# One block for the tail of a decoder layer: output projection, LayerNorm, gate and up, RMSNorm and down projection, pipelined over pairs of row tiles

## The chip, the cores and the metric

The kernel runs on one core of one Trainium2 chip. The metric is the device time of one execution in microseconds. The core has a matrix engine (TensorE, PE in the profile, with its weight loads as PEld), a vector engine (VectorE, DVE), an activation engine (ScalarE, ACT), GpSimd (POOL), and SyncE (SP), which here only issues DMAs. Each engine runs its own instructions in order; semaphores order them against each other.

## The reference, cut to what matters

A decoder layer: causal self attention with grouped heads, cross attention over 1024 context rows with weights and rows rounded to integers, and a gated feed forward part with ternary weights. The batch is 2 x 512 rows of 512 elements, so there are 1024 rows, eight tiles of 128. The change concerns what follows cross attention:

```
# o: 1024 x 512 (cross attention), x: residual
s = max(max|o| / 127, 1e-8);  x += round(o / s) @ wo_int.T * (s * s_wo) + bo
y = layernorm(x)                                  # per row
sy = 127 / max(max|y|, 1e-5);  yq = round(y * sy) / sy
h = silu(yq @ wg.T) * (yq @ wu.T)                 # 2048 wide, ternary weights
h = ln_weight * h * rsqrt(mean(h*h) + 1e-6)
sh = 127 / max(max|h|, 1e-5);  hq = round(h * sh) / sh
x += hq @ wd.T
```

## The kernel before, in words

The program is a list of blocks, and each engine ends one block before the next begins. The self attention and context blocks come first, then `cross_queries_block`, `cross_attention_block`, and the three blocks of the tail.

`cross_output_block` (lines 1487 to 1586) works on all eight tiles phase by phase. DVE takes the row maxima of the attention output (1553) and makes scales; ACT multiplies and adds a rounding constant (`round_product`, 987); DVE takes the constant off and writes bf16 integers (`take_round_off`, 992); PE transposes them (1518); DVE copies them out of PSUM with a clip (`clip_out`, 997); PE multiplies by `woT` (1528), four matmuls a tile; DVE scales (1578), adds to `X` (1568) and takes LayerNorm statistics (1572). POOL adds the bias to `X` (1536). SP loads the bias and issues the twelve transposing loads of the ternary weights (`FeedForward.load`, 1674 to 1681).

`ffn_rows_block` (1589 to 1647) aggregates the statistics of all tiles, takes the square root on ACT (1620), normalises on DVE (120), takes maxima (1636), and quantises and transposes the rows (987, 992, 1613, 997) into `yT`.

`ffn_block` (1684 to 1884) has two phases. The first runs over 32 items (j, t), j a group of 512 hidden columns and outermost, t a row tile. Per item PE makes a gate and an up product, four matmuls each (1733, 1739), into two banks each; ACT takes silu (1783) and the square sum (1791); DVE makes the hidden product (1828) and, for four tiles at a time, maxima (1836); POOL multiplies by the norm's weight (1815). The hidden array holds all eight tiles, so that the scales of all rows are made at once after item 31 (1846 to 1856, with a square root on ACT at 1799). The second phase runs over the tiles: rounding on ACT (987), integers on DVE (992), sixteen transposes on PE (1754) into four banks, evacuation on DVE (997), sixteen down matmuls (1765), the last add (1875) and the store (1721).

In `cross_attention_block` POOL prepares the ternary weights in 24 pieces (`ternary`, 1306 to 1316): two loads ahead, three operations a piece (1309, 1310, 1313) and a store.

## Time and profile before

| | |
|---|---|
| median of 3 runs | 1076.98 us (1076.96 to 1079.47) |
| profiled execution | 1076.53 us, span 1074.6 us |
| PE busy, share of the span | 921.0 us, 86% |
| DVE | 742.5 us, 69% |
| ACT | 571.4 us, 53% |
| POOL | 283.5 us, 26% |
| mean granted TensorE clock | 0.932 of full speed |

The profile is one execution with a record of each instruction. The span is the time from its first to its last record; the execution's own time is 1.9 us longer. Busy shares are means over the whole span, so they don't tell which engine bounds a stage. The views of the tail below do.

### The profile page before, as it was taken

The page shows a single profiled execution, that of the slowest core. Times are in us where ns is not written, and L with a number is a line of the kernel's source. Part 1 is how long each engine was busy: PE and PEld are TensorE (multiplying, and loading weights), DVE is VectorE, ACT ScalarE, POOL GpSimd, SP SyncE. Part 2 cuts the span into 40 slices and gives each one's busy share as a digit, 9 for nine tenths or more (in the row PEclk, how much of TensorE's full clock was granted, in tenths as well). Part 3 has the DMA queues.
Part 4 walks back from the last instruction along what each step waited for, and adds up shares of the span by engine and source line. Part 5 has one row for each costly group of instructions (what it writes and reads, how often), then busy time and mean ns, then how long its engine had stood idle before and what let it go on. Part 6 is the DMA issues. An engine that isn't in the chain of part 4 may idle for free. (4 is left out here: it accounts for less than half of the span.)

```text
span 1074.6 us, 17019 instructions
## 1 busy us (share of the span) xinstructions
PE 921.0 (86%) x5602; PEld 678.6 (63%) x5614; DVE 742.5 (69%) x1646; ACT 571.4 (53%) x1156; POOL 283.5 (26%) x190
## 2 busy tenths in 40 slices
PE   6987886898998999899984599999999996429958
PEld 5865764786887888788773256666666664214434
DVE  3421762786768677776856778888888885976765
ACT  3346331564446455454622377888888784137751
POOL 0112000000000000000000057898889850306700
PEclk9998898998999999999997779999999999659979
DMA  5899522002001100100005698867877511900001
GB/s 181 276 356 369 165 65 98 20 2 69 21 1 43 35 10 0 59 29 0 10 1 113 225 261 214 206 159 212 219 192 171 144 39 33 213 37 3 0 10 69
DMA packets 94356, 116.35 MB, mean 108 GB/s; under 512 B 32673, under 2 KB 61985, under 8 KB 94177
## 3 DMA queue, kind: packets, MB, share of 16 engines
q1 hardware_dynamic: 85360, 83.98, 28.9%
q0 software_dynamic: 8944, 31.73, 8.9%
q8 instruction: 28, 0.46, 0.2%
q14 instruction: 24, 0.19, 0.1%
HBM read 83.18 MB, written 26.21 MB: 102 GB/s over the span
## 5 line engine op out<-in xcount | busy, mean ns | idle before, releaser
L1440 DVE CUSTOM_DVE_ANT_0 xprobs<-xscore,mask_half 128x1024 f32<-128x1024 f32 x128 | 155.2, 1215 | 9.6 <-PE xscore L1339 5.6
L1398 ACT ACTIVATE xprobs<-xprobs,xneg_max 128x1024 f32<-128x1024 f32 x128 | 146.2, 1143 | 4.9 <-DVE xneg_max L1440 4.7
L1304 POOL DMA_DIRECT2D ffn_weight_rows<-in_wg x8 | 5.8, 726 | 514.5 <-POOLq L1041 514.4
L1352 PE MATMUL xtrans<-identity,xprobs 128*128 128x128 f32 x1024 | 135.8, 276 | 3.8 <-ACT xprobs L1398 2.0
L1352 PEld LDWEIGHTS xtrans<-identity,xprobs 128*128 128x128 f32 x1024 | 118.7, 141 | 26.5 <-ACT xprobs L1398 8.7
L808 ACT ACTIVATE probsT_hi<-trans_bank 128x128 fp32r<-128x128 f32 (+3 forms) x128 | 55.3, 432 | 135.4 <-PE trans_bank L726 76.3
L1451 DVE COPY xprobsT<-xtrans 128x512 f32<-128x512 f32 x128 | 88.5, 691 | 45.0 <-issue 22.2
L1339 PE MATMUL xscore<-packed_k,packed_q 128*128 128x512 f32 x256 | 98.2, 468 | 11.9 <-PEq L1041 8.9
L1409 ACT ACTIVATE xprobsT<-xtrans 128x512 f32<-128x512 f32 x128 | 76.4, 597 | 58.3 <-PE xtrans L1352 56.9
L798 ACT ACTIVATE probs<-probs,neg_max 128x512 f32<-128x512 f32 (+3 forms) x128 | 71.8, 561 | 44.0 <-DVE neg_max L895 41.2
L1310 POOL TENSOR_SCALAR ffn_weight_rows<-ffn_weight_rows 128x1024 f32<-128x1024 f32 x24 | 87.4, 3643 | 2.2
L86 PE MATMUL proj_bank<-normT_hi,qk_weights_hi 128*128 128x512 f32 x160 | 67.4, 421 | 21.0 <-DVE qk_weights_lo L854 21.0
L1339 PEld LDWEIGHTS xscore<-packed_k,packed_q 128*128 128x128 f32 x256 | 40.5, 198 | 66.6 <-issue 46.1
L1368 PE MATMUL xout_bank<-xprobsT,quad_v 128*32 128x256 f32 x1024 | 81.8, 391 | 0.3 <-DVE xprobsT L1451 0.3
L901 DVE RECIPROCAL inv_denominator<-denominator 128x1 f32<-128x1 f32 x128 | 20.3, 159 | 86.0 <-PE score_bank L88 73.1
L1313 POOL TENSOR_SCALAR ffn_weight_ternary<-ffn_weight_rows 128x1024 bf16<-128x1024 f32 x24 | 66.6, 2776 | 22.6 <-DMA ternary_wu<-ffn_weight_ternary 9.4
L914 DVE TENSOR_TENSOR probsT_lo<-trans_bank,probsT_hi 128x128 fp32r<-128x128 f32 (+3 forms) x128 | 62.2, 486 | 12.7 <-ACT probsT_hi L808 11.1
L87 PE MATMUL proj_bank<-normT_lo,qk_weights_hi 128*128 128x512 f32 x160 | 66.2, 414 | 0.0
L88 PE MATMUL proj_bank<-normT_hi,qk_weights_lo 128*128 128x512 f32 x160 | 66.1, 413 | 0.0
L895 DVE CUSTOM_DVE_ANT_0 probs<-score_bank,causal 128x512 f32<-128x512 f32 (+3 forms) x128 | 60.5, 472 | 3.4 <-PE score_bank L88 3.1
L726 PE MATMUL trans_bank<-identity,probs 128*128 128x128 f32 x320 | 56.5, 275 | 0.7 <-DVE probsT_lo L914 0.6
L1815 POOL TENSOR_TENSOR ffn_hidden<-ffn_hidden,wo_then_ln_weight 128x512 f32<-128x512 f32 x32 | 40.6, 1271 | 61.7 <-ACT xattn_out L1791 61.7
(217 smaller groups left out, 2153.4 us busy)
## 6 DMA issues: line engine op xcount, KB each, us to landing
packed_k<-keys_split SPq DMA_DIRECT2D x32, 512.0 KB, 13.4
packed_q<-queries_split SPq DMA_DIRECT2D x32, 256.0 KB, 5.7
keys_split<-key_hi SPq DMA_DIRECT2D x16, 256.0 KB, 4.8
keys_split<-key_lo SPq DMA_DIRECT2D x16, 256.0 KB, 5.8
ctx_rows<-in_wg POOLq DMA_DIRECT2D x8, 512.0 KB, 8.6
ctx_rows<-in_wu POOLq DMA_DIRECT2D x8, 512.0 KB, 7.2
values_scratch<-value_out SPq DMA_DIRECT2D x16, 256.0 KB, 2.3
ctx_rows<-in_wd POOLq DMA_DIRECT2D x8, 512.0 KB, 7.5
```

The costliest lines, as they stand in the source:

```text
L86: nc.tensor.matmul(out, stat_hi, mov_hi, start=start, stop=False)
L87: nc.tensor.matmul(out, stat_hi, mov_lo, start=False, stop=False)
L798: nc.scalar.activation(sl, sl, ACT.Exp, bias=nmax[:, h % 2, i:i + 1], scale=-1.0, accum_out=den[:, h % 2, i:i + 1]).then_inc(s["exp_done"], 1)
L1310: chain.link(nc.gpsimd.tensor_scalar(w, w, -ROUND, 1.0, ALU.add, ALU.min))
L1313: chain.link(nc.gpsimd.tensor_scalar(wtern[:, :], w, -1.0, None, ALU.max))
L1339: last = nc.tensor.matmul(p_s[i % 2][:, n * 512:n * 512 + 512], qp[qq][:, h, q0:q0 + P], kp[qq][:, h, n * 512:n * 512 + 512], start=True, ...
L1352: last = nc.tensor.transpose(p_t[hp][:, h2, t * P:t * P + P], S[u % 2][:, (2 * hp + h2) * HT + t, lb * P:lb * P + P], k.ident[:, :])
L1368: last = nc.tensor.matmul(p_o[u % 2][32 * h:32 * h + 32, 0, :], vp[qq][:, lb, 32 * h:32 * h + 32], PT[:, lb % 4, h, :], start=lb == 0, sto ...
L1398: nc.scalar.activation(sl, sl, ACT.Exp, bias=nmax[:, u % 2, i:i + 1], scale=-1.0, accum_out=den[:, u % 2, i:i + 1]).then_inc(s["exp"], 1)
L1409: nc.scalar.activation(PT[:, lb % 4, 0:2, :], p_t[0][:, :, :], ACT.Copy).then_inc(s["ev_a"], 1)
L1440: nc.vector.tensor_tensor_reduce(S[u % 2][:, i, :], p_s[i % 2][:, :], mask[UNITS[u][1]][:, i % HT, :], -1.0, BIG, ALU.add, ALU.min, nmax[: ...
L1451: nc.vector.tensor_copy(PT[:, lb % 4, 2:4, :], p_t[1][:, :, :]).then_inc(s["ev_v"], 1)
```

## The change

The three blocks of the tail become one, `tail_block`. It counts slots from -8 to 40, and every engine writes its instructions in the order of the slots. The 32 items now run with the tile outermost (t, j), one item a slot from slot 0. The tiles are handled in four pairs u. In slots 8(u-1) to 8u the front of pair u runs (output scales, quantisation, projection, statistics, normalisation, row scales, quantisation, transposes; steps o = 0 to 8), and in slots 8u+9 to 8u+16 its back (root of the hidden rows, scales, rounding, integers, transposes, down product, last add; o = 9 to 16). So in the middle each slot holds an item of one pair, a front step of the next and a back step of the one before.

Work also moves between engines. Output and row quantisation goes from ACT and DVE to POOL (two passes each); the add of the projected rows goes from DVE to POOL; the evacuations of the transposes go from DVE to ACT, without the clip; normalisation goes from DVE to ACT; the square is taken over a whole tile (2048 columns) once instead of over 512 four times, and so is the maximum; the square roots on ACT are replaced by a power of minus one half on POOL and one Newton step on DVE. The bias is loaded and added at the end of the cross attention block. PSUM: two gate and two up banks stay; output and row transposes share one bank, hidden transposes have one instead of four, the output product has one instead of three, the down product one instead of two. The hidden array becomes `H` for two tiles and `Z` (weighted) for four. `ff.load` comes behind the load of the norm's weight.

```diff
@@ -1322,6 +1322,12 @@
                 pool.sem_inc(s_mask[half], GROUPS // B)
             for n in range(NPIECE):
                 ternary(n)
+            bias = wrow[:, 0, 0:E]
+            pool.dma_start(bias, io["xbo"].rearrange("(a n) -> a n", a=1).to_broadcast([P, E])).then_inc(s_row[0], 16)
+            pool.wait_ge(s_row[0], (NPIECE // 2 + 1) * 16)
+            for t in range(NT):
+                chain.step(nc.gpsimd.tensor_tensor(k.X[:, t, :], k.X[:, t, :], bias, ALU.add))
+            chain.sync()
             pool.wait_ge(s_stored, NPIECE * 16)
 
         @block.tensor
@@ -1484,171 +1490,6 @@
...
-def cross_output_block(k, O, ff):
...
-def ffn_rows_block(k, ff):
...
+def newton_step(nc, chain, total, out, tmp):
+    chain.link(nc.vector.tensor_tensor(tmp, out, out, ALU.mult))
+    chain.link(nc.vector.tensor_tensor(tmp, tmp, total, ALU.mult))
+    chain.link(nc.vector.tensor_scalar(tmp, tmp, -0.5, 1.5, ALU.mult, ALU.add))
+    chain.link(nc.vector.tensor_tensor(out, out, tmp, ALU.mult))
...
+    FIRST, END = -PAIR, (NT // 2 - 1) * PAIR + 17
...
+        def front(slot):
+            return [(u, slot - (u - 1) * PAIR) for u in range(NT // 2) if 0 <= slot - (u - 1) * PAIR <= PAIR]
+        def back(slot):
+            return [(u, slot - u * PAIR) for u in range(NT // 2) if PAIR < slot - u * PAIR <= 16]
...
+            sp.dma_start(lnw[:, :], io["lnw"].rearrange("(a n) -> a n", a=1).to_broadcast([P, FF])).then_inc(s["lnw"], 16)
+            ff.load(sp)
...
+            def product(i):
+                t, j = divmod(i, NJ)
+                pe.wait_ge(s["y_T"], t + 1)
                 if t == 0:
...
+            def transpose_rows(t):
+                pe.wait_ge(s["y_int"], t + 1)
+                if t % 2:
+                    pe.wait_ge(s["y_T"], t)
+                else:
+                    pe.wait_ge(s["o_T"], t + 2)
...
+            def transpose_hidden(t, hf):
+                i = 2 * t + hf
+                pe.wait_ge(s["h_int"], t + 1)
+                if i:
+                    pe.wait_ge(s["h_T"], i)
...
+            for slot in range(FIRST, END):
+                if 0 <= slot < ITEMS:
+                    product(slot)
+                for u, o in front(slot):
+                    if o == 1:
+                        transpose_out(2 * u)
+                    elif o == 2:
+                        transpose_out(2 * u + 1)
+                        project_out(2 * u)
+                    elif o == 3:
+                        project_out(2 * u + 1)
+                    elif o in (7, 8):
+                        transpose_rows(2 * u + o - 7)
+                for u, o in back(slot):
+                    if o in (11, 12):
+                        transpose_hidden(2 * u, o - 11)
+                    elif o == 13:
+                        transpose_hidden(2 * u + 1, 0)
+                        down(2 * u)
+                    elif o == 14:
+                        transpose_hidden(2 * u + 1, 1)
+                    elif o == 15:
+                        down(2 * u + 1)
...
+            def normalise(t):
+                act.wait_ge(s["rstd"], t // 2 + 1)
+                if t >= 2:
+                    act.wait_ge(s["y_int"], t - 1)
+                nc.scalar.activation(y[:, t % 2, :], X[:, t, :], ACT.Identity, bias=nbias[:, t:t + 1],
+                                     scale=rstd[:, t:t + 1]).then_inc(s["y_there"], 1)
...
+            def square(t):
+                act.wait_ge(s["hid"], NJ * (t + 1))
+                if t:
+                    act.wait_ge(s["ssq"], t)
+                nc.scalar.activation(junk[:, :], H[:, t % 2, :], ACT.Square, accum_out=ssq[:, t:t + 1])\
+                    .then_inc(s["ssq"], 1)
...
+            for slot in range(FIRST, END):
+                if 0 <= slot < ITEMS:
+                    silu(slot)
+                for u, o in front(slot):
+                    if o in (1, 2):
+                        evacuate_out(2 * u + o - 1)
+                    elif o == 5:
+                        normalise(2 * u)
+                        normalise(2 * u + 1)
+                    elif o in (7, 8):
+                        evacuate_rows(2 * u + o - 7)
+                for t in range(NT):
+                    if slot == NJ * t + NJ + 1:
+                        square(t)
+                for u, o in back(slot):
+                    if o in (10, 11):
+                        round_hidden(2 * u + o - 10)
+                    elif o == 12:
+                        evacuate_hidden(2 * u, 0)
+                        evacuate_hidden(2 * u, 1)
+                    elif o in (13, 14):
+                        evacuate_hidden(2 * u + 1, o - 13)
...
+            def quantise_out(t):
+                pool.wait_ge(s["o_inv"], t // 2 + 1)
+                chain.link(nc.gpsimd.tensor_scalar(rows[t], rows[t], soinv[:, t:t + 1], ROUND, ALU.mult, ALU.add))
+                if t >= 2:
+                    pool.wait_ge(s["o_tr"], t - 1)
+                nc.gpsimd.tensor_scalar(oq[:, t % 2, :].rearrange("p (a b c) -> p a b c", a=2, b=2), rows[t], -ROUND,
+                                        None, ALU.add).then_inc(s["o_int"], 1)
...
+            def hidden_root(u):
+                two = slice(2 * u, 2 * u + 2)
+                pool.wait_ge(s["ssq"], 2 * u + 2)
+                chain.link(nc.gpsimd.tensor_scalar(ssq[:, two], ssq[:, two], FF * RMS_EPS, None, ALU.add))
+                nc.gpsimd.tensor_tensor(hr[:, two], ssq[:, two], minus_half[:, :], ALU.pow).then_inc(s["h_root"], 1)
...
+            for slot in range(FIRST, END):
+                if 0 <= slot - 1 < ITEMS:
+                    weight(slot - 1)
+                for u, o in front(slot):
+                    if o == 0:
+                        quantise_out(2 * u)
+                        quantise_out(2 * u + 1)
+                    elif o in (3, 4):
+                        add_out(2 * u + o - 3)
+                    elif o == 5:
+                        root(u)
+                    elif o == 6:
+                        quantise_rows(2 * u)
+                        quantise_rows(2 * u + 1)
+                for u, o in back(slot):
+                    if o == 9:
+                        hidden_root(u)
...
+            def hidden_scales(u):
+                two = slice(2 * u, 2 * u + 2)
+                chain.sync()
+                dve.wait_ge(s["h_root"], u + 1)
+                newton_step(nc, chain, ssq[:, two], hr[:, two], tmp[:, two])
+                chain.link(nc.vector.scalar_tensor_tensor(amax[:, two], amax[:, two], ROOT, hr[:, two], ALU.mult,
+                                                          ALU.mult))
+                chain.link(nc.vector.tensor_scalar(amax[:, two], amax[:, two], 1e-5, 1.0 / 127.0, ALU.max, ALU.mult))
+                chain.step(nc.vector.tensor_scalar(scd[:, two], amax[:, two], wdq[:, 2:3], None, ALU.mult))
+                chain.link(nc.vector.reciprocal(inv[:, two], amax[:, two]))
+                chain.link(nc.vector.scalar_tensor_tensor(inv[:, two], inv[:, two], ROOT, hr[:, two], ALU.mult,
+                                                          ALU.mult))
+                dve.sem_inc(s["h_inv"], 1)
...
+            for slot in range(FIRST, END):
+                if 0 <= slot - 1 < ITEMS:
+                    hidden(slot - 1)
+                for u, o in front(slot):
+                    if o == 0:
+                        scale_out(u)
+                    elif o == 3:
+                        dequantise_out(2 * u)
+                    elif o == 4:
+                        dequantise_out(2 * u + 1)
+                        statistics(2 * u)
+                    elif o == 5:
+                        statistics(2 * u + 1)
+                        norm_scales(u)
+                    elif o == 6:
+                        scale_rows(u)
+                for t in range(NT):
+                    if slot == NJ * t + NJ + 1:
+                        maximum(t)
+                for u, o in back(slot):
+                    if o == 10:
+                        hidden_scales(u)
+                    elif o in (11, 12):
+                        integers(2 * u + o - 11)
+                    elif o in (14, 16):
+                        add(2 * u + (o - 14) // 2)
...
-            cross_output_block(k, O, ff)
-            ffn_rows_block(k, ff)
-            ffn_block(k, ff, out)
+            tail_block(k, ff, out)
```

## Rows read from the trace of the kernel before

**Rows 1.** Stages of the tail: PE, PEld, DVE, ACT, POOL busy, clock, DMA share, GB/s.

```profile
907.30:963.60 56.30, 14.78 (x95) 9.53 (x96) 51.24 (x98) 13.75 (x18) 10.92 (x8) 0.61 0.63 117
963.60:1021.30 57.70, 56.63 (x250) 25.39 (x256) 37.03 (x40) 42.53 (x95) 38.05 (x30) 0.97 0.05 19
1021.30:1033.70 12.40, 0.00 (x0) 0.00 (x0) 7.37 (x18) 5.73 (x7) 2.53 (x2) 0.67 0.00 0
1033.70:1072.20 38.50, 37.37 (x252) 21.35 (x256) 23.61 (x31) 12.88 (x7) 0.00 (x0) 0.93 0.13 49
1072.20:1074.60 2.40, 0.00 (x0) 0.00 (x0) 0.00 (x0) 0.00 (x0) 0.00 (x0) 1.00 0.29 109
```

**Rows 2.** Timeline of the output block's start: start us, us, engine, line, tiles.

```profile
907.29 2.47 DVE L1553 TENSOR_REDUCE xout_scale<-xattn_out 128x1 f32<-128x512 f32 x4 [0.64 <-PEq L1238]
...
918.78 1.46 PE L1518 MATMUL xo_bf_bank<-identity,ffn_hidden 128*128 128x128 bf16 x12 [12.59 <-DVE ffn_hidden L992]
```

**Rows 3.** Groups of the tail, shapes apart: count, busy us, mean ns, idle before.

```profile
L1815 POOL TENSOR_TENSOR ffn_hidden<-ffn_hidden,wo_then_ln_weight 128x512 f32<-128x512 f32 x32 | 40.6, 1271 | 61.7 <-ACT xattn_out L1791 61.7
...
L1828 DVE SCALAR_TENSOR_TENSOR ffn_hidden<-up_bank,up_scale,xattn_out 128x512 f32<-128x512 f32 x32 | 23.4, 748 | 20.6 <-PE up_bank L1739 20.6
L1783 ACT ACTIVATE xattn_out<-gate_bank,gate_scale 128x512 f32<-128x512 f32 x32 | 22.0, 687 | 12.5 <-PE gate_bank L1733 12.5
L1791 ACT ACTIVATE xattn_out<-ffn_hidden 128x512 f32<-128x512 f32 x32 | 19.9, 623 | 3.6 <-DVE ffn_hidden L1828 3.6
L1836 DVE TENSOR_REDUCE hid_max<-ffn_hidden 128x4 f32<-128x2048 f32 x8 | 18.2, 2279 | 2.1 <-POOL ffn_hidden L1815 2.1
L987 ACT ACTIVATE xattn_out<-ffn_hidden,round,hid_inv_scale 128x2048 f32<-128x2048 f32 x8 | 16.3, 2086 | 10.3 <-DVE hidden_int L992 8.1 <-DVE hid_inv_scale L1856 2.3
...
L1536 POOL TENSOR_TENSOR x<-x,ffn_hidden 128x512 f32<-128x512 f32 x8 | 10.9, 1397 | 36.2 <-DMA ffn_hidden<-in_xbo 36.2
...
L992 DVE TENSOR_SCALAR hidden_int<-xattn_out 128x2048 bf16<-128x2048 f32 x8 | 9.8, 1220 | 2.9 <-ACT xattn_out L987 2.9
...
L1791 ACT ACTIVATION_READ_ACCUMULATOR xattn_out<-ffn_hidden 128x1 f32 x32 | 6.1, 191 | 0.0
...
L987 ACT ACTIVATE ffn_hidden<-ffn_hidden,round,row_scale 128x512 f32<-128x512 f32 x8 | 5.9, 803 | 9.9 <-DVE row_scale L1640 6.0 <-DVE ffn_hidden L992 3.9
...
L1409 ACT ACTIVATE xprobsT<-xtrans 128x512 f32<-128x512 f32 x6 | 3.6, 597 | 5.9 <-PE xtrans L1352 5.9
...
L98 DVE TENSOR_TENSOR rstd<-rstd 128x8 f32<-128x8 f32 x2 | 0.3, 168 | 0.1
```

**Rows 4.** Line 1309 on POOL, duration ns min/median/max; then a group of POOL.

```profile
L1309 POOL TENSOR_SCALAR ffn_weight_rows<-ffn_weight_rows,ffn_weight_scale x24: 1115/1130/1141, 629.0 to 866.9; 128x1024 f32<-128x1024 f32 x24
...
L1313 POOL TENSOR_SCALAR ffn_weight_ternary<-ffn_weight_rows 128x1024 bf16<-128x1024 f32 x24 | 66.6, 2776 | 22.6 <-DMA ternary_wu<-ffn_weight_ternary 9.4 <-DMA ternary_wg<-ffn_weight_ternary 8.4 <-DMA ternary_wd<-ffn_weight_ternary 3.4
```

**Rows 5.** DVE and POOL together: line 992, and DVE's timeline at 912.

```profile
L992 DVE TENSOR_SCALAR ffn_hidden<-ffn_hidden x16: 415/428/1487, 913.3 to 960.1; 128x512 bf16<-128x512 f32 x16
...
912.71 0.32 DVE L1556 TENSOR_SCALAR xout_scale<-xout_scale 128x4 f32<-128x4 f32 x1
```

**Rows 6.** Chain that ended last, in order of time, PE's steady pieces.

```profile
970.83 0.86 PE gate_bank L1733 x4
...
1041.83 0.89 PE f_bf_bank L1754 x16
1042.72 3.45 PE gate_bank L1765 x16
```

**Rows 7.** Stretches of 2 us: PE busy and granted clock (columns as in group 1).

```profile
934.00:936.00 2.00, 1.02 (x4) 0.32 (x4) 2.00 (x4) 0.00 (x0) 0.00 (x0) 1.00 1.32 157
936.00:938.00 2.00, 0.00 (x0) 0.00 (x0) 2.00 (x4) 0.00 (x0) 0.00 (x0) 0.68 1.16 264
...
1024.00:1026.00 2.00, 0.00 (x0) 0.00 (x0) 1.05 (x1) 0.88 (x1) 0.92 (x1) 0.86 0.00 0
```

**Rows 8.** Issues of the up weights on SP: duration ns, first and last start us.

```profile
L1678 SPq DMA_TRANSPOSE ffn_weightsT<-ternary_wu x4: 1705/2060/2272, 911.6 to 925.8; - x4
```

439 lines of the change are left out of this document (162 added, 277 removed).

## The prediction

> **What bounds the kernel now.** I read the stages of the tail first, because the change touches nothing of weight before it. The three blocks run from 907.3 us to the end of the span at 1074.6, so 167.3 us. In the first 56.3 us (output projection, LayerNorm, rows) DVE is busy for 51.2 and PE for 14.8, at a mean clock of 0.61: DVE is the bound. In the next 57.7 us (gate and up) PE is busy for 56.6: PE is the bound. Then PE does nothing for 12.4 us while the scales of the hidden rows are made, then it is busy for 37.4 of 38.5 us (down projection), and 2.4 us go to the last store [rows 1]. So 68.7 us of the 167.3 lie where TensorE has little or nothing to do. That is what an overlap could at most take out, if nothing else were in the way.
>
> Then the groups and the chain, for unit prices. One gate or up product (four matmuls) takes 0.86 us, so an item (t, j) takes 1.73; eight transposes take 0.53 (16 in 0.89 to 1.06 with the gap), sixteen down matmuls 3.45 [rows 6]. ACT: silu 0.69, evacuation of 512 columns 0.60, rounding 512 columns 0.80 and 2048 columns 2.09, so 0.83 ns a column; that gives 1.02 for evacuating 1024 columns and 2.1 for a square of 2048 (0.62 for 512, 1.28 for the other 1536, 0.19 to read the accumulator). DVE: hidden product 0.75, maximum of 2048 columns 2.28, integers of 2048 columns 1.22, statistics 0.7 (also one pass over 512 columns), a linked operation on a few columns 0.2 (0.17 and a gap). POOL: weighting 512 columns 1.27 [rows 3].
>
> **The change, part by part.** *Bias.* The add of the output bias (eight POOL adds, 10.9 us, and one DMA) moves to the end of the cross attention block behind the ternary weights. POOL is idle for 36.2 us ahead of line 1536 [rows 3], so it costs nothing; without that cover it would be 14 us.
>
> *Weights.* The twelve transposing loads are issued behind one 1 MB load. Before, the eighth was issued at 925.8 [rows 8]. It serves j = 3, wanted at about 936 by the sum below, so some 10 us are left: nothing.
>
> *Work in all.* Per pair of row tiles PE needs 8 items at 1.73, two projections at 0.86, transposes of out, rows and hidden (0.5, 0.5, 2.1) and two down products at 3.45: 25.6 us, or 102 for four pairs. DVE per pair: hidden 5.8, maxima 4.6, integers 2.4, adds 1.5, dequantisations 1.5, statistics 1.4, two reductions for the output scales and one for the rows 2.4, some 25 small operations 5: 25 us. ACT: 22. POOL: eight weightings 10.2, two adds 2.6, eight passes of quantisation. Of these passes the first (mult, add) is 0.57, half of line 1309's 1.13. The second (add, written as bf16) has no row: it lies between 0.57 and 1.39, half of line 1313's 2.78, which has the same output type but a max [rows 4]. I take 0.6, since only the arithmetic differs there. The new power of minus one half on two columns has no row either; I take 0.5 with its link, between 0.17 (a DVE operation of that size) and 2 (more than any 512 column pass but one). So no engine is full, and what counts is the order. All four engines go through the same slots, and each item waits for the one two before it on ACT and DVE.
>
> *The rule on elementwise work.* Line 1309's 1.13 us for 1024 columns stands beside 0.61 for 1024 on DVE, half of 1.22 [rows 3, 4]: 1.85 times. The Trainium skill, "GPSIMD Engine Reference", section "Key points", says that DVE is structurally about twice as fast for elementwise work, and the trace agrees. As an estimate by that rule the second pass would be 0.86, twice the 0.43 that DVE has for it; five such passes lie on the path, so the sum would be 1.3 us longer.
>
> *Filling, 20.8 us.* Pair 0 before the first product: two reductions and the scales on DVE 1.65 (four took 2.47 [rows 2]); quantisation of one tile on POOL 1.25; transposes at half clock 0.5 (12 took 1.46 [rows 2]); evacuation 0.8 with its waits; the second tile's transposes and the first projection at half clock 2.4; dequantisation 0.9; second projection 1.9; dequantisation 0.9; add on POOL 1.3; statistics 0.7; aggregate, variance 0.6; power 0.5; Newton step and bias 1.0; two normalisations 1.6; reduction of 1024 columns and scales 2.1; quantisation 1.3; transposes, evacuation 1.4. First product at 928.1.
>
> *Window 0, 23.6 us.* Items 0 to 7 with the front of pair 1. PE alone has 17 us. But item 7 waits for hidden(5), and on DVE that stands behind statistics, Newton step and the first maximum, until 19.3 after the start. Then come the row scales (1.8), quantisation 1.2, transposes and evacuation 1.2: item 8 can start at 23.6.
>
> *Windows 1 and 2, 33.2 and 32.7 us.* Each has front, items and back of three pairs. The path from its start: item and row transposes 2.0; gate of the second item 1.1; silu, then output evacuation behind its transposes 1.8; the square 2.1, to 7.0. POOL's root 0.6; the scales of the hidden rows, nine small DVE operations, 1.9; rounding 2.1; integers 1.3: to 12.9. To this I add the port. Line 992 takes 0.43 us for 512 columns alone, up to 1.49 beside POOL's add, POOL's add beside it takes 1.40 in the mean against 1.27 for a weighting [rows 3], and a four column tensor_scalar takes 0.32 in place of 0.17: one waits until the other has ended [rows 5]. Here POOL starts a weighting of 1.27 directly behind the root and an add just ahead of the integers, so I take two waits of 1.2 (each lies between nothing and a whole weighting of 1.27): the first hidden transposes start at 15.3. By then PE had 9 us to do. It idles for 6, since item 12 stands behind these transposes in its queue. After it: 0.5, item 1.73, wait for the evacuation behind silu 1.4, 0.5, item 1.73, 0.5, down 3.45, item and transposes 2.6, item and transposes 2.1, down 3.45: 17.9, so 33.2 with nothing hidden. In window 2 the front is 0.5 ahead.
>
> *The rule on the port.* The rows show the wait for operations with one SBUF input; for two inputs no row shows one. The Trainium skill, "SBUF — State Buffer", section "SBUF: two separate sides", says that the shared pair is locked for a whole instruction also against a vector operation with two SBUF inputs. By it the Newton step waits from its first multiplication, 1.2 us in all; if only its third operation waits, 0.4 later, that is 0.8, and over three windows the sum would be 1.2 us shorter.
>
> *Window 3 and the drain, 57.9 us.* No front, so item 31 ends at 26.5, of which 5 us are the same idle time. Then hidden 0.9 and weighting 1.3; the maximum on DVE stands behind add(5), which waits for down(5) at 30: it ends at 33.1. Scales 1.9, rounding 2.1, integers 1.3, transposes and evacuations of tile 6 4.5 at half clock, tile 7's first transposes 1.0, down(6) 5.1 partly at half clock, transposes, evacuation 1.8, down(7) 3.5, add 0.9, store 2.4 [rows 1]: with the passing 57.9.
>
> *Clock.* After 936 PE rests, and its granted clock falls from 2.4 to 1.2 GHz within 2 us; after 1021.3 it falls at about 1025. From 934 to 936, with 1.02 us of matmuls in 2, it was high [rows 7]. In window 3 PE idles for 5 us: it falls, and the next 3 us at half rate cost 1.7. In windows 1 and 2 the idle time is cut by a projection; I count one of the two, 1.7.
>
> Sum: 20.8 + 23.6 + 33.2 + 32.7 + 57.9 + 3.4 = 171.6 us against 167.3: 4.3 us more. The profiled execution took 1076.5 us around its span of 1074.6, the median of the runs is 0.4 above it, so 1076.98 + 4.3 = 1081.3, say 1081. The overlap takes the 56 us down to 21 and gives nearly all of it back in idle slots.
>
> **Rivals.** *The engines overlap, faster.* The place is the chain from the square of the second tile to the hidden transposes. If it hides behind PE's own work, the windows are PE's 25.6 and 2 of waits: 5.5 saved in each of windows 1 and 2, 5 in window 3, 3.4 of clock: 19 less, 1062. It decides from the point where square to transposes takes no longer than PE's own work in that stretch, 4.5 us in place of 10.4. For it: no engine has more than 26 of 33 us. Against it: the operations in it have rows, and they sum to 8 without any wait.
>
> *POOL is slow.* With 1.39 for the second pass and 2 for the root: 3.2 in the fill, 3.2 in window 0, 3 in each middle window, 1.6 in the last: 14 more, 1095. For it: line 1313. Against: line 1309.
>
> *The clock stays high and the port costs little.* Minus 3.4 and half of the six waits (3.6): 171.6 - 7 = 164.6, 1074; with either of the two alone 1078. For it: the full clock from 934 to 936, between rests of 0.8 us. Against: PE rests here for 3.
>
> **How the numbers follow.** The forecast has 0.42 (its own range 1076 to 1087), overlap 0.28, slow POOL 0.14, clock and port 0.16. Range 1063 to 1094, between the first two rivals. A measurement can tell 0.3% (3.2 us) from nothing. Faster: overlap 0.28 and a quarter of the last, 0.32. Same: 0.12 of the last and 0.10 of the forecast, 0.22. Slower: 0.32 and 0.14, 0.46.
>
> **What would show it.** First product at about 928; item 8 at 952; hidden transposes of tile 0 some 15 us later with PE idle for two stretches of 3 us; POOL passes of 0.6; item 31 done at 1044 to 1046 and 31 us behind it. If PE idles less than 2 us a window between items 9 and 12, the forecast is wrong towards faster; if POOL's row passes or roots exceed 1 us, towards slower.

## The result, and the profile after

| | kernel before | changed kernel |
|---|---|---|
| median | 1077.33 us (11 runs) | 1084.97 us (11 runs) |
| ratio to the kernel before | | 1.0067, 95% interval 1.0053 to 1.0082 |
| profiled execution | 1076.53 us, span 1074.6 | 1086.44 us, span 1084.5 |
| start of the tail in its trace | 907.3 us | 907.8 us |
| length of the tail | 167.3 us | 176.7 us |

The change makes the kernel 0.67% slower. All of the 9.9 us between the two spans but 0.5 lie in the tail. The stages of the changed kernel answer to [rows 1]: the filling up to the first product; window 0, up to the first product of item 8; windows 1 and 2, up to the first products of items 16 and 24; then a stretch to the end of item 31, which is cut 2.7 us ahead of item 24 and so overlaps with the row above it; and the drain behind item 31. From item 24 to the end of the span it is 59.8 us. The columns are start and end, length, busy time of PE, PEld, DVE, ACT and POOL with counts, granted clock, DMA share, GB/s.

```profile
907.80:931.76 23.96, 5.18 (x20) 1.99 (x21) 9.05 (x25) 3.35 (x6) 11.12 (x12) 0.56 1.07 221
931.76:957.43 25.67, 19.25 (x87) 8.48 (x90) 15.64 (x30) 12.33 (x17) 19.82 (x18) 0.83 0.39 81
957.43:991.78 34.35, 28.91 (x148) 13.68 (x151) 23.46 (x43) 20.49 (x24) 26.64 (x24) 0.89 0.02 9
991.78:1024.74 32.96, 28.01 (x151) 13.32 (x152) 22.51 (x40) 20.49 (x24) 24.73 (x22) 0.90 0.05 17
1022.00:1052.90 30.90, 24.81 (x128) 12.07 (x130) 16.36 (x22) 17.52 (x20) 13.37 (x12) 0.89 0.05 18
1052.90:1084.50 31.60, 16.12 (x80) 7.88 (x79) 9.09 (x16) 10.26 (x9) 2.33 (x4) 0.78 0.07 25
```

Before, a stretch of 57.7 us had PE busy for 56.6 at a clock of 0.97 [rows 1]. Now no stretch has an engine that is full: PE is the busiest in the middle, with 28.9 of 34.4 and 28.0 of 33.0 us at a clock of 0.89 and 0.90, and POOL has 27 and 25, DVE 23. The bound is the order. Where the order makes PE wait is read from PE's timeline. Its columns are start, length, engine, line, operation, tiles, and in brackets the idle time before with what ended it.

```profile
951.46 1.86 PE L1599 MATMUL up_bank<-ffn_weightsT,norm_intT 128*128 128x512 bf16 x4 [2.86 <-DVE ffn_hidden L1866]
955.74 0.61 PE L1631 MATMUL row_bf_bank<-identity,norm_int 128*128 128x128 bf16 x4 [2.42 <-POOL norm_int L1771]
...
971.68 0.72 PE L1620 MATMUL xo_bank<-oss_out_weight_and_scale,xout_intT 128*128 128x512 bf16 x2 [3.71 <-DVE xout_scaled L1830]
...
1004.42 1.48 PE L1620 MATMUL xo_bank<-oss_out_weight_and_scale,xout_intT 128*128 128x512 bf16 x3 [4.04 <-DVE xout_scaled L1830]
...
1037.72 1.03 PE L1640 MATMUL hidden_bf_bank<-identity,hidden_int 128*128 128x128 bf16 x8 [5.68 <-DVE hidden_int L992]
...
1064.71 1.03 PE L1640 MATMUL hidden_bf_bank<-identity,hidden_int 128*128 128x128 bf16 x8 [8.21 <-DVE hidden_int L992]
1066.95 1.01 PE L1640 MATMUL hidden_bf_bank<-identity,hidden_int 128*128 128x128 bf16 x8 [1.21 <-ACT hidden_intT L1723]
...
1070.40 5.38 PE L1651 MATMUL down_bank<-ffn_weightsT,hidden_intT 128*128 128x512 bf16 x15 [0.22 <-issue]
...
1077.35 3.63 PE L1651 MATMUL down_bank<-ffn_weightsT,hidden_intT 128*128 128x512 bf16 x16 [1.12 <-ACT hidden_intT L1723]
```

PE waits once in window 0 for the hidden product of DVE and then for POOL's integers of the rows; once in each middle window for 3.7 and 4.0 us in front of the second projection; once for 5.68 us in window 3, and in the drain for 8.21 and then for each evacuation. The projection waits for DVE's dequantisation, which stands in DVE's queue behind the scales of the hidden rows.

The groups show what the new operations cost: count, busy us, mean ns, then the idle time before them. They answer to [rows 3, 4, 5].

```profile
L1763 POOL TENSOR_TENSOR x<-x,xout_scaled 128x512 f32<-128x512 f32 x8 | 14.1, 1766 | 4.8 <-DVE xout_scaled L1830 4.8
...
L1771 POOL TENSOR_SCALAR norm_int<-norm 128x512 bf16<-128x512 f32 x8 | 11.9, 1491 | 0.7
L1758 POOL TENSOR_SCALAR xout_int<-xattn_out 128x512 bf16<-128x512 f32 x8 | 11.9, 1488 | 0.7
...
L1755 POOL TENSOR_SCALAR xattn_out<-xattn_out,xout_inv_scale 128x512 f32<-128x512 f32 x8 | 5.6, 695 | 1.8 <-DVE xout_inv_scale L1824 1.8
...
L1521 DVE TENSOR_TENSOR newton<-rstd 128x2 f32<-128x2 f32 x8 | 4.2, 529 | 9.8 <-POOL rstd L1782 6.5 <-POOL rstd L1776 3.3
...
L1782 POOL TENSOR_TENSOR rstd<-square_sums,minus_half 128x2 f32<-128x2 f32 x4 | 2.9, 718 | 0.3
```

The second pass of each quantisation on POOL (L1758 and L1771) takes 1.49 us, more than twice the first (0.70), though both run over 512 columns. It isn't a wait for DVE: all sixteen took 1.48 to 1.50 us, the one at 910.44 too, when DVE had nothing to do. DVE's Newton step begins with L1521, whose mean is 529 ns while its neighbours on two columns take 0.16 us.

The two terms that the forecast put at nothing were nothing: POOL had rested for 17.29 us when the tail began, so the adds of the bias were covered, and PE waits for no load of weights.

### The profile page after: what moved, and what is told of

It is laid out like the page before. It is cut to its first block and busy times, and to the rows that moved or that the text cites. A ratio compares the mean times of both kernels' runs of the same rounds, so it can differ in the third digit from the quotient of the medians.

```text
span 1084.5 us, 17064 instructions
## 1 busy us (share of the span) xinstructions
PE 934.0 (86%) x5601; PEld 680.8 (63%) x5614; DVE 719.4 (66%) x1636; ACT 581.4 (54%) x1128; POOL 337.8 (31%) x244
## 5 line engine op out<-in xcount | busy, mean ns | idle before, releaser
L86 PE MATMUL proj_bank<-normT_hi,qk_weights_hi 128*128 128x512 f32 x160 | 67.6, 422 | 19.8 <-DVE qk_weights_lo L854 19.8
L86 PE MATMUL proj_bank<-o_weights_hi,attn_outT_hi 128*128 128x512 f32 x128 | 52.4, 410 | 4.8 <-DVE x L934 3.4
```

Of the source, the lines that this page charges most:

```text
L86: nc.tensor.matmul(out, stat_hi, mov_hi, start=start, stop=False)
```

## The experiments

All are edits of the changed kernel. Where I compare two of them "by the ratios", it is the difference of their ratios to the kernel before, times 1077 us. Beside these I give the length of the tail in the profiled execution, counted from the first reduction of the output scales to the end of the span (176.7 us in the changed kernel, 167.3 in the kernel before). The two don't tell the same: the tail started between 904.1 and 912.6 us in these traces, though nothing ahead of it was edited, so a single span is uncertain by some us. The length of most stretches repeats within 0.8 us, but not that of window 0: in the six traces with the changed kernel's code up to item 8 and no unread matmuls there it is 25.7 to 27.2 us, and with the other form of POOL's pass 24.4 to 26.2. Most of these differences are made by its first items, which run at half clock for a shorter or a longer time: item 2 starts 5.2 us after the first product in the changed kernel and 6.8 in the run with unread matmuls in the drain. The intervals of the ratios are 1.5 to 3 us to either side, so a difference of less than 3 us between two edits is seldom clear of noise.

### Another form of POOL's second pass

```diff
-nc.gpsimd.tensor_scalar(oq..., rows[t], -ROUND, None, ALU.add)
+nc.gpsimd.tensor_scalar(oq..., rows[t], 1.0, -ROUND, ALU.mult, ALU.add)
```
(and the same for the rows behind the LayerNorm.)

> The changed kernel, with the second quantisation pass on POOL written as times 1 and minus the rounding constant (two operations) in place of minus the constant alone; the values are the same. In the changed kernel that pass takes 1.49 us against 0.70 for the first pass, where I had taken 0.6. If the form with a single operation is slow, the pass falls to about 0.7: two passes of 0.8 saved on the path in the fill, two in window 0, one in each middle window, so 4 to 5 us less than the changed kernel (1080 to 1081). If it is the bf16 output that is slow, the pass stays at 1.5 or becomes longer and the time stays at 1085.

Measured: 1079.00 us, ratio 1.0013 (0.9999 to 1.0027), tail 171.1 us: 5.6 us less in the tail and 5.8 by the ratios (4 to 5 were expected). The groups of this kernel:

```profile
L1771 POOL TENSOR_SCALAR norm_int<-norm 128x512 bf16<-128x512 f32 x8 | 4.9, 618 | 0.7
```

The pass that multiplies by one and then adds takes 0.62 us, and the lone add 1.49, with the same input, the same bf16 output and the same width. So the type of the output alone doesn't make it slow; written in the other form, the same pass is fast. That isn't a rule that two operations are fast. The kernel before has three operations on 1024 columns in `ternary`: multiply and add at 1.13 us (line 1309), a lone max written as bf16 at 2.78 (line 1313) [rows 4], and add and min, two operations with f32 output, at 3.64:

```profile
841.08 3.64 POOL L1310 TENSOR_SCALAR ffn_weight_rows<-ffn_weight_rows 128x1024 f32<-128x1024 f32 x1
```

Only multiply and then add has been seen to be fast. The filling takes 21.3 us in place of 24.0: 2.7, three passes of 0.87. Window 0 takes 24.4 in place of 25.7; item 2 starts 5.2 us after the first product in both traces, so this is not the clock.

### No weighting between the root and the Newton step

```diff
 for slot in range(FIRST, END):
+    for u, o in back(slot):
+        if o == 10:
+            pool.wait_ge(s["h_inv"], u + 1)
     if 0 <= slot - 1 < ITEMS:
         weight(slot - 1)
```

> The changed kernel, with one wait more: POOL does not start the weighting behind the root of the hidden rows before DVE has made their scales. If the two wait for each other at the port, the first multiplication of the Newton step falls from 1.14 to 0.16 us in each of the three pairs that have it, so the rounding starts 1.0 earlier and the total falls by 2 to 3 us (1082 to 1083), although POOL is held back by 2 us. If the 1.14 us have another cause, it stays at 1.14 and the time stays at 1085 or rises, since the weightings come later.

Measured: 1084.26 us, ratio 1.0057 (1.0040 to 1.0074), which overlaps with the changed kernel's interval; tail 173.8 us. The Newton step in the source view of the changed kernel (count, then min/median/max in ns), and its group in this one:

```profile
L1521 DVE TENSOR_TENSOR newton<-rstd x8: 160/161/1143, 923.5 to 1059.5; 128x2 f32<-128x2 f32 x8
```

```profile
L1521 DVE TENSOR_TENSOR newton<-rstd 128x2 f32<-128x2 f32 x8 | 1.3, 161 | 10.1 <-POOL rstd L1782 6.7 <-POOL rstd L1776 3.3
```

The slow ones are gone: the mean falls from 529 to 161 ns, so POOL's weighting was what this operation waited for. PE's wait in window 3 fell from 5.68 to 4.97, and the down product of tile 6 from 5.38 to 4.72, since more of it ran at the high clock. Windows 1 and 2 are 34.0 and 32.0 in place of 34.4 and 33.0, and it is 57.0 in place of 59.8 from item 24 on, so 4.0 less in this one trace. The wait is real and is 1 us long at three places. What it costs in the end is open: the ratios show 1.1, which these runs don't tell from nothing, and not from the 2 to 3 expected either.

### The back part one slot later

```diff
-                    if o in (11, 12):
-                        transpose_hidden(2 * u, o - 11)
+  ... the same under `for u, o in back(slot - 1)`, and so the
+      integers (DVE), evacuations (ACT), down products and adds
```

> The changed kernel, with the integers, hidden transposes, their evacuations, the down products and the last adds one slot later, the rounding and all before it unchanged. If TensorE stands idle because the hidden transposes are queued ahead of items that could run (5.7 us of idle time before them in window 3, 3.7 and more in windows 1 and 2), one item of 1.73 us moves into the gap in each of three windows: 4 to 6 us less (1079 to 1081). If the slots are bound by the other engines' work or by the handover between engines, the time stays within 1 us of 1085.

Measured: 1103.48 us, ratio 1.0232 (1.0209 to 1.0255), tail 196.1. This is 18.5 us slower than the changed kernel, where I had expected 4 to 6 us faster: windows 1 and 2 take 39.7 and 40.9 us in place of 34.4 and 33.0. DVE's timeline shows why (window 1 of this kernel, start and length):

```profile
981.39 0.16 DVE L1521 TENSOR_TENSOR newton<-rstd 128x2 f32<-128x2 f32 x1 [0.81 <-POOL rstd L1781]
...
982.26 2.28 DVE L1876 TENSOR_REDUCE hid_scale<-ffn_weighted 128x1 f32<-128x2048 f32 x1
984.45 1.22 DVE L992 TENSOR_SCALAR hidden_int<-ffn_weighted 128x2048 bf16<-128x2048 f32 x1
```

ACT's timeline of the same stretch:

```profile
982.38 1.52 ACT L1704 ACTIVATE norm<-x,neg_mean_rstd,rstd 128x512 f32<-128x512 f32 x2 [1.56 <-DVE neg_mean_rstd L1851]
...
985.69 1.00 ACT L1727 ACTIVATE hidden_intT<-hidden_bf_bank 128x1024 bf16<-128x1024 bf16 x1
```

and PE's:

```profile
986.84 1.01 PE L1644 MATMUL hidden_bf_bank<-identity,hidden_int 128*128 128x128 bf16 x8 [5.89 <-ACT hidden_intT L1727]
```

The integers of tile 1 (L992), which started at 975.16 in the changed kernel, now start at 984.45, behind the statistics, the Newton step of the next pair and a maximum of 2.28 us. The evacuation, at 976.47 in the changed kernel, starts at 985.69, behind two normalisations and the square. PE waits 5.89 us there, and for the hidden evacuations 16.6 us in all, in place of 3.7. Moving a step later takes it off one wait and puts it into the next queue, where the front of the next pair has its longest operations. From item 24 to the end it is 65.0 us in place of 59.8.

### A warm clock for the filling

```diff
 elif o in (7, 8):
+    if u == 0 and o == 7:
+        for n in range(36): (unread matmul of 512 columns, into up_bank1)
     transpose_rows(2 * u + o - 7)
```

> The changed kernel, with 36 matmuls of 512 columns that nobody reads, put on TensorE into the rest before the first row transposes of the fill (11 us of rest). They cost nothing while TensorE waits for POOL. The row transposes and the first two products then run at 2.4 in place of 1.2 GHz: item 0 and the up half after it 2 us earlier. If the next front's chain starts from these items, the whole is 1.5 to 2 us shorter (1083); if window 0 is set by the vector engine and POOL alone, the time stays at 1085.

Measured: 1084.62 us, ratio 1.0066 (1.0041 to 1.0091), tail 175.1. The first products of items 0 and 2 in this kernel, then that of item 2 in the changed kernel, whose first product (1.89 us) was at 931.76:

```profile
930.67 1.04 PE L1593 MATMUL gate_bank<-ffn_weightsT,norm_intT 128*128 128x512 bf16 x4 [0.69 <-ACT norm_intT L1709]
...
934.58 1.03 PE L1593 MATMUL gate_bank<-ffn_weightsT,norm_intT 128*128 128x512 bf16 x4
...
936.99 1.03 PE L1593 MATMUL gate_bank<-ffn_weightsT,norm_intT 128*128 128x512 bf16 x4
```

The clock was high: item 2 starts 3.9 us after the first product in place of 5.2, and window 0 takes 24.5 us in place of 25.7, less than in any other trace with this form of POOL's pass. So the time lost at half clock in the first items does reach item 8: the projections of the next pair stand behind these items in PE's queue, and its rows follow from them. The filling (23.8) changes by 0.2. The median is the same, but its interval is 2.7 us to either side and doesn't tell the 1.5 to 2 us expected from nothing.

### Both halves of the hidden transposes behind item 12

```diff
-                    if o in (11, 12):
-                        transpose_hidden(2 * u, o - 11)
+                    if o == 12:
+                        transpose_hidden(2 * u, 0)
+                        transpose_hidden(2 * u, 1)
```

> The changed kernel, with the first hidden transposes of a pair moved on TensorE alone behind the next item (12, 20, 28); every other engine keeps its order. The late run moved the vector and the scalar engine's steps too, and their integers and evacuations came to stand behind the norm's chain of the next front. If TensorE's own queue order costs what I said, the item fills the rest before the transposes and 1.5 to 2 us are saved in each of windows 1 to 3: 4 to 6 us, 1079 to 1081. If the order on the other two engines sets the time (the rival), less than 1 us is gained.

Measured: 1082.78 us, ratio 1.0046 (1.0027 to 1.0066), tail 175.1: 1.6 us less in the tail and 2.3 by the ratios (the intervals overlap), where I had expected 4 to 6. PE's timeline of window 1 and of window 3:

```profile
970.30 1.36 PE L1620 MATMUL xo_bank<-oss_out_weight_and_scale,xout_intT 128*128 128x512 bf16 x3 [3.65 <-DVE xout_scaled L1831]
...
1034.01 1.04 PE L1599 MATMUL up_bank<-ffn_weightsT,norm_intT 128*128 128x512 bf16 x4 [2.35 <-DVE ffn_hidden L1867]
1036.48 1.04 PE L1640 MATMUL hidden_bf_bank<-identity,hidden_int 128*128 128x128 bf16 x8 [1.43 <-DVE hidden_int L992]
1039.34 1.01 PE L1640 MATMUL hidden_bf_bank<-identity,hidden_int 128*128 128x128 bf16 x8 [1.83 <-ACT hidden_intT L1724]
```

In the middle windows the wait is as before (3.65 us, in front of the projection), and the windows are as long, 34.4 and 33.1: the transposes weren't what held PE up there. (In the changed kernel the integers of tile 0 were there at 973.33 and their transposes started at 973.38, behind the second projection, which had waited until 971.68.) The two halves now stand together, and PE waits 1.21 us between them in both windows for the evacuation, in place of 0.92 and 0.33; no run parts this from the order. In window 3, which has no projection, the wait of 5.68 splits into 2.35 and 1.43 and a product moves into it; from item 24 on it is 57.7 us in place of 59.8. What I had put into the forecast, that PE rests because the next item stands behind the transposes, holds in window 3 alone.

### The squares and maxima of odd tiles one slot earlier

```diff
-if slot == NJ * t + NJ + 1:
+if slot == NJ * t + NJ + 1 - t % 2:
```
for the square (ACT) and the maximum (DVE), on top of the other form of POOL's pass.

> The kernel with two-operation passes (1079.0), with square and maximum of each odd tile one slot earlier, before the next item's silu. The chain from the square to the hidden transposes then starts up to 3 us earlier in windows 1 to 3 and in the drain not at all. If that chain sets the window, each is 1.5 to 3 us shorter: 1070 to 1075. If the windows are set by the work of the engines, or if silu comes too late in its place, it stays within 1 us of 1079.

Measured: 1076.02 us, ratio 0.9978 (0.9955 to 1.0000), tail 164.3 us against 171.1 with the form alone. The windows are 31.6 and 30.1 us in place of 34.9 and 31.8. The tail says 6.8 less, the ratios 3.8 (4 to 9 were expected); this trace's tail started latest of all, at 912.6. The median lies 1 us outside the expected range. PE's timeline, in front of the second projections of windows 1 and 2:

```profile
970.74 1.02 PE L1620 MATMUL xo_bank<-oss_out_weight_and_scale,xout_intT 128*128 128x512 bf16 x3 [1.05 <-DVE xout_scaled L1831]
...
1001.09 0.81 PE L1620 MATMUL xo_bank<-oss_out_weight_and_scale,xout_intT 128*128 128x512 bf16 x3 [1.94 <-DVE xout_scaled L1831]
```

These waits were 3.67 and 3.65 with the form alone. With the square started a slot earlier the whole chain behind it comes earlier, and the place where PE waits with it. That is the chain of the forecast, from the square to the hidden transposes, and it is the part of the windows that was to be had.

### Unread matmuls in the drain

```diff
+if slot == ITEMS:
+    pe.wait_ge(s["hid"], ITEMS)
+    for n in range(32): (unread matmul of 512 columns, into up_bank0)
```

> The changed kernel, with 32 matmuls of 512 columns that nobody reads on TensorE behind the fifth tile's down product and the last item, where it rests for 8.2 us until the last pair's integers are there. In the changed kernel the transposes of tile 6 and half of its down product then run at 1.2 GHz: three times 0.4 and 5.38 in place of 3.6. If the clock stays high, the end comes 2.5 to 3 us earlier: 1082. It has no cost elsewhere.

Measured: 1082.24 us, ratio 1.0042 (1.0024 to 1.0059), 2.7 us less by the ratios, which is the number expected; the trace doesn't show the mechanism expected. PE's timeline:

```profile
1053.37 7.07 PE L1670 MATMUL up_bank<-ffn_weightsT,norm_intT 128*128 128x512 bf16 x31
1061.73 0.62 PE L1640 MATMUL hidden_bf_bank<-identity,hidden_int 128*128 128x128 bf16 x8 [1.29 <-DVE hidden_int L992]
1063.55 1.01 PE L1640 MATMUL hidden_bf_bank<-identity,hidden_int 128*128 128x128 bf16 x8 [1.20 <-ACT hidden_intT L1728]
...
1066.57 3.62 PE L1651 MATMUL down_bank<-ffn_weightsT,hidden_intT 128*128 128x512 bf16 x8
1070.41 1.68 PE L1651 MATMUL down_bank<-ffn_weightsT,hidden_intT 128*128 128x512 bf16 x7 [0.22 <-issue]
```

The first transposes behind the rest ran in 0.62 us in place of 1.03. The next ones still took 1.01, and PE waited 1.20 us for each evacuation between them. The unread work of 7.07 us ended 1.3 us before the integers came, and behind the second wait the clock was low again. The down product of tile 6, from 1066.57 to 1072.09, took 5.5 us, no less than the 5.38 of the changed kernel: its first eight matmuls took 3.62 us. From the first transposes of tile 6 to the end it is 19.1 us in place of 19.8, so the drain gave 0.7 and not 2.5 to 3. The tail was as long as the changed kernel's (176.7): window 0 was 1.5 us longer, at half clock in its first items, and from item 24 on it was 1.4 shorter. That the median agrees with the expectation is luck as far as this trace tells.

### All five edits

> All together: two-operation passes, POOL held until the hidden scales are made, items first on TensorE, odd squares and maxima early, and the clock kept high in the drain. If the causes add up, 6 + 1 + 4 + 6 + 3 = 20 us less than the changed kernel's 1085, so 1065, which is 1% faster than the kernel before. If they share one slack (the rival), the gain is that of the largest and the clock's alone, 1073 to 1076.

Measured: 1066.06 us, ratio 0.9885 (0.9858 to 0.9913), 19.6 us less than the changed kernel by the ratios, tail 160.2 us. It is 1.15% faster than the kernel before. In the tails the single edits give 5.6 (form), 2.9 (hold), 1.6 (item first), 6.8 (earlier) and nothing (drain) to 16.9, and this run 16.5. By the ratios they give 5.8, 1.1, 2.3, 3.8 and 2.7, so 15.7 of 19.6. So they add up within the noise, which speaks against one shared slack. The drain's part isn't what it was alone, though. Here the integers of tile 6 were there when the unread matmuls ended, PE's transposes followed without a wait at 0.62 us, and the down product took 3.62: from the first transposes of tile 6 to the end it is 16.2 us in place of 19.8. This is the run in which the clock was kept high in the drain. The stages are 21.3, 26.2, 30.9, 29.3 and 52.6 us, and window 0 didn't gain over the changed kernel: its item 2 came 6.7 us after the first product in place of 5.2. Two of PE's waits that are left, and the down product of tile 6:

```profile
969.72 0.61 PE L1640 MATMUL hidden_bf_bank<-identity,hidden_int 128*128 128x128 bf16 x8 [1.38 <-ACT hidden_intT L1729]
...
1052.58 0.61 PE L1640 MATMUL hidden_bf_bank<-identity,hidden_int 128*128 128x128 bf16 x8 [1.21 <-ACT hidden_intT L1729]
...
1054.83 3.62 PE L1651 MATMUL down_bank<-ffn_weightsT,hidden_intT 128*128 128x512 bf16 x16
```

The hidden bank has one buffer: a half of 1024 columns must be evacuated (1.02 us on ACT) before PE may write the next, seven waits of 1.20 to 1.57 us with 9.7 us in all. In window 0 PE still waits 2.83 us for the hidden product.

### A second bank for the hidden transposes

The bank for the rows' transposes has the same size and is free in slots 11 to 14.

```diff
-last = nc.tensor.transpose(b_h[:, ...
+last = nc.tensor.transpose((b_h, b_f)[hf][:, ...
```
with the waits of the two users on each other.

> The changed kernel with the odd hidden halves transposed into the row bank, which is free then, in place of all halves into one bank. Theory, the single bank costs in the drain alone: of the 3.7 us that PE waited for the evacuations of hidden halves in the changed kernel, two waits of 1.21 us stand behind item 31 (at 1066.95 and 1069.17) and the one in window 2 was 0.33; in the windows item 12 lies between the two halves and covers the evacuation. So 2.4 to 3 us less, ratio to the kernel before about 1.004, and windows 1 and 2 as long as before (34.3 and 33.0 us). Rival, the evacuation holds up all windows, since ACT makes it behind other work: then windows 1 and 2 are 1 us shorter each as well and the ratio is about 1.001.

Measured on the changed kernel: 1080.45 us, ratio 1.0044 (1.0027 to 1.0061), tail 171.6 in place of 176.7, all of it behind the first product of item 24 (54.4 in place of 59.8 us); the middle windows are as long, 34.4 and 33.0. By the ratios it is 2.5 less (the intervals overlap), what the theory had; the single trace shows 5.1. The timeline of the drain:

```profile
1060.59 1.04 PE L1644 MATMUL hidden_bf_bank<-identity,hidden_int 128*128 128x128 bf16 x8 [8.20 <-DVE hidden_int L992]
1061.42 1.06 PE L1644 MATMUL row_bf_bank<-identity,hidden_int 128*128 128x128 bf16 x8
1062.83 1.01 PE L1644 MATMUL hidden_bf_bank<-identity,hidden_int 128*128 128x128 bf16 x8 [0.35 <-ACT hidden_intT L1727]
1064.07 4.02 PE L1655 MATMUL down_bank<-ffn_weightsT,hidden_intT 128*128 128x512 bf16 x15 [0.22 <-issue]
```

The down product of tile 6 starts 3.5 us after the first hidden transposes, in place of 5.7, and takes 4.02 in place of 5.38, so more of it ran at the high clock.

> The version with all five edits, with the second bank too. There both halves stand together behind item 12, and PE waits 1.38 and 1.49 us in window 1, 1.39 and 1.48 in window 2, 1.57 in window 3 and 1.21, 1.20 in the drain (9.7 us in all with that for the last down product, which stays at 1.34). Theory, PE is the bound there and these waits are time: 5 to 8 us less, 1059 to 1061 us, ratio 0.982 to 0.984. Rival, with the bank wait gone the same time comes out as a wait for DVE (the hidden product, already 0.55 to 2.83 us of PE's waits): only the drain's 2.4 us are won, 1063.5 us.

Measured, on top of the five edits: 1064.54 us, ratio 0.9886 (0.9865 to 0.9907), the same as without the second bank (0.9885); tail 158.7 in place of 160.2. I had expected 5 to 8 less. The stage behind item 24 takes 48.6 in place of 52.6, but windows 1 and 2 take 32.2 and 30.7 in place of 30.9 and 29.3. PE's timeline in window 1:

```profile
980.88 0.55 PE L1633 MATMUL row_bf_bank<-identity,norm_int 128*128 128x128 bf16 x4 [2.35 <-POOL norm_int L1781]
981.22 5.19 PE L1655 MATMUL down_bank<-ffn_weightsT,hidden_intT 128*128 128x512 bf16 x15
```

and the windows of the same stretch (columns as above):

```profile
978.50:980.90 2.40, 0.05 (x2) 0.02 (x2) 2.10 (x7) 2.40 (x4) 1.68 (x4) 1.00 0.00 0
980.90:986.30 5.40, 5.35 (x20) 2.38 (x22) 4.10 (x6) 0.69 (x2) 5.24 (x7) 0.68 0.14 52
```

PE came to the rows' transposes 2.35 us before POOL had their integers, its granted clock, 1.00 until then, fell to a mean of 0.68, and the down product took 5.19 us in place of 3.62. In the version before, the two waits for evacuations in this window were 1.38 and 1.49 us long and stood 9 us apart, and PE went on at 1.00 from 978.5 to 985.5. So the two waits that went came back as one wait for another engine, and with the half clock behind it that one cost more than they did. I read this from the two traces; no run holds the clock high there to part the wait from the clock. The rival had a wait for another engine and nearly the time (1063.5), but named DVE's hidden product.

> The version before this with two changes of order: the maximum of each even tile moves one slot later, behind the row scales, and ACT evacuates the first half of each odd tile ahead of the two normalisations. In window 0 the maximum of tile 0 (2.28 us) stood on DVE between the Newton step and hidden product 4, and PE waited 2.83 us for the hidden product and 2.35 for the rows. Theory: 2.3 us less in window 0, another 0.5 to 1 from the evacuations, 1056 to 1058 us if the version before gives 1060. Rival: the maximum only changes its place in DVE's queue and delays hidden product 6 in place of 4, so item 8 starts as late as before: no difference over 1 us.

Measured: 1063.25 us, ratio 0.9877 (0.9859 to 0.9896), tail 156.7. It doesn't stand apart from the version before. Window 0 is 24.4 in place of 25.9 (2.3 expected). Of these 1.5 us, 0.3 are the clock of the first items; PE's wait for the hidden product fell from 2.83 to 0.66 us, and the one for the rows' integers behind it rose from 2.36 to 3.31. In windows 1 and 2 PE's wait for the integers falls to 1.21, but behind it come 1.24 us for DVE's add, since the maximum now stands in front of the add in DVE's queue, and the down product is at half clock again:

```profile
978.98 0.40 PE L1633 MATMUL row_bf_bank<-identity,norm_int 128*128 128x128 bf16 x4 [1.21 <-POOL norm_int L1784]
980.61 5.30 PE L1655 MATMUL down_bank<-ffn_weightsT,hidden_intT 128*128 128x512 bf16 x15 [1.24 <-DVE x L1913]
```

## Why the prediction was right, and where it was not

The forecast was 1081 us, in words a little slower, with 0.46 for slower by over 0.3%. It came to 1084.97, slower by 0.67%. The mechanism was right: the order sets the time, and the overlap gives back in waits of PE what it takes out of the stages where PE had rested. The tail shows the terms:

| term | forecast | measured | with the other form of POOL's pass |
|---|---|---|---|
| filling | 20.8 | 24.0 | 21.3 |
| window 0 | 23.6 | 25.7 | 24.4 |
| window 1 | 33.2 | 34.4 | 34.9 |
| window 2 | 32.7 | 33.0 | 31.8 |
| from item 24 to the end | 57.9 and 1.7 clock | 59.8 | 58.7 |
| clock in a middle window | 1.7 | in the windows | in the windows |
| sum | 171.6 | 176.7 | 171.1 |

*The term that was mis-sized.* It is the second quantisation pass, taken at 0.6 us with bounds of 0.57 and 1.39. It measured 1.49, above the upper bound. I set line 1313 aside "since only the arithmetic differs there", and the arithmetic is what mattered: as multiply and add the pass is 0.62, as a lone add 1.49. I had read line 1313 as different for its max; it is also a lone operation written as bf16, as the pass is, and was the nearest row, 1.39 for 512 columns. The price of the root was 0.72 (0.93 with its link) in place of 0.5, and the first pass was 0.70 in place of 0.57: half of a pass of 1024 columns was too little by 0.13. Against the changed kernel, the other form gives back 2.7 us in the filling, 1.3 in window 0 and 1.6 in the rest, which is nearly the whole of what the forecast missed in the tail. That the sum would then have been met within 0.5 us is luck in part: window 1 would have been 1.7 us above its term and the stretch from item 24 on 0.9 below. The rival "POOL is slow", with 0.14, was in part what came: I had put it at 14 us with 2 us for the root, and what came of it was 5.6; its price for the pass, 1.39, was much nearer than mine, and of its 2 us for the root 0.72 came. The sign that the forecast had named, row passes over 1 us, was there.

*The rule on elementwise work.* The Trainium skill, "GPSIMD Engine Reference", section "Key points", says DVE is about twice as fast for elementwise work. Here no single factor holds: POOL's 0.62 for multiply and add is 1.4 times the 0.43 that DVE takes for the same pass as a lone add [rows 5], and POOL's own lone add at 1.49 is 3.5 times that. The estimate by that rule was 0.86, still 0.63 short.

*The rule on the port.* The Trainium skill, "SBUF — State Buffer", section "SBUF: two separate sides", says that the shared pair of ports is held for a whole instruction, also against a vector operation with two SBUF inputs. The trace agrees: L1521, which reads two, took 1.14 us when a weighting had begun just before and 0.16 without it, and with POOL held it always took 0.16. The forecast had taken two waits of 1.2 on the path, and one of them was this, 1.0 us. The second, before the integers, didn't come on the first tile's: they took 1.23 us, and it was POOL's add, begun 0.08 us after them, that took 2.28 in place of 1.27. The second tile's integers took 1.60: they began at 975.16, while a weighting ran from 974.42 to 975.68. So who begins first goes on, and the other loses 0.4 to 1.0 here. What the first wait is worth at the end is open (1.1 us by the ratios, within the noise).

*PE's rest in the windows.* The forecast had 6 us of rest between items 9 and 12 "since item 12 stands behind these transposes in its queue", and this step was wrong for the middle windows. PE rests 3.7 and 4.0 us, in front of the second projection: DVE's dequantisation stands behind the hidden rows' scales in DVE's queue. The size of the window was near (34.4 and 33.0 against 33.2 and 32.7) because the scales stand in the same chain from the square, but the place was not, and so moving the transposes gave 2 us in place of 4 to 6. The first hidden transposes came 16.0 us into window 1 and 14.0 into window 2, for 15.3 and 14.8. The chain itself was right: one slot earlier shortened both windows.

*Window 3 and the drain.* Item 31 was to be done 28.2 us into window 3, and was after 28.2 (1024.74 to 1052.9); 31.4 us were to follow, and 31.6 did. The wait of 5 us is 5.68; the maximum stands behind the add of tile 5, which began at 1056.55; the down product of tile 6 took 5.38 for 5.1. The evacuations, 1.21 us each, were in it.

*Clock.* The forecast counted a fallen clock in window 3 and in one of the two middle windows. It fell in all three: behind 971.6 the windows view of the changed kernel has it at 0.59, behind 1004.4 and behind 1037.7 at 0.50, each time after a wait of 3.7 us or more, at whose start it had been 1.00. One of these stretches (columns as above):

```profile
1004.40:1006.80 2.40, 2.38 (x12) 1.28 (x12) 2.33 (x3) 2.40 (x3) 2.40 (x3) 0.50 0.00 0
```

The gate product that began at 1006.58 took 1.91 us in place of 1.03. The forecast also put nothing on the clock in window 0, and there it was low twice. The first product took 1.89 us, and item 2 started 5.2 us after it where it took 3.9 with the clock high: this and the form of POOL's pass, each worth some 1.3 us, make up what window 0 took more than its term (25.7 for 23.6). And behind the waits of 2.86 and 2.42 us at its end the clock was 0.50, so that window 1 began at half clock: item 9 started 3.4 us after item 8, where item 17 started 1.95 after item 16. That is about what window 1 is longer than window 2; no run holds the clock high there to show it. The rival that the clock stays high didn't come.

*Overlap, the rival with 0.28.* It needed the square to hide behind PE's work. In the changed kernel it doesn't. With the five edits the windows are 30.9 and 29.3 against its 27.6, so of the 5.5 us that it had for each some 3.5 came; the time of 1066 us against its 1062 is as near only because the filling (2.7) and the stretch from item 24 on (7.2) gave the rest, the latter in part by work that isn't needed.

*What stays open.* The median says that the change with the other form costs 0.13% (0.9999 to 1.0027) and the tails 3.8 us (0.35%). It may lie ahead of the tail, where the starts vary by 8 us between traces, or in the tail of a single trace; no run here settles it. Why the lone add is slow on POOL wasn't tried, nor a max or min beside a multiplication. No run takes the clock of the middle windows away from their waits.

## What to carry to other kernels

Software pipelining over in-order engines is priced as the longest chain through one slot order, not as the sum of busy times: look at what stands ahead of each step in every queue it passes, and move a step earlier where a wait is to go, since moving it later puts it into the next stage's queue. Where a wait of PE goes away, look at the next one and at the granted clock behind it. In window 1, two waits of 1.38 and 1.49 us, 9 us apart, left it at 1.00, and one of 2.35 brought the next stretch to 0.68. But short waits are no safe side: waits of 1.21 and 1.24 us with 0.40 us of transposes between them (the last run) did the same, and so did 1.29 and 1.20 in the drain. The clock at the start of a stage belongs in its price too. Before a new operation is priced by a row of the same size, check that its form is the same: the same operations in the same number, not the output type or the width alone.

## What the runs showed of the hardware that I had not expected

- On POOL, 512 columns of f32 to bf16: a lone add of a constant takes 1.49 us, a multiplication by 1.0 and the same add 0.62. Two operations don't make it fast by themselves: add and min took 3.64 us for 1024 columns.
- The first pass (multiply and add, 512 columns) is 0.70 us against 1.13 for 1024 [rows 4]. An estimate from these two: a straight line through them leaves 0.27 that doesn't depend on the width.
- A two-column DVE operation with two SBUF inputs took 1.14 us when a weighting of POOL had begun just before, and 0.16 otherwise.
- POOL's add of 512 columns took 2.28 us when DVE's integers had begun just before (1.27 alone), and the integers took 1.60 when a weighting of POOL was running (1.23 alone).
- In the drain, 7.07 us of unread matmuls that ended 1.3 us before the next work kept only the first transposes at full clock (0.62 us), and the down product took 5.5 us. In the run where nothing came between, it took 3.62.
- With the clock high at the first product of the pipeline, item 2 started 3.9 us after it, in place of 5.2 to 6.8.
